# Spreading the router's weights with row groups, a third bank, and a new order of VectorE's work

## The diff under test

- `spread`: for each of the two rows of a tile one matmul per weight, with the 32 partitions of that weight as its rows and all 128 channels as its columns; the three weights go to three banks of their own. The selection matrix is one array, loaded in one transfer.
- Layer 1's result goes to the `p_v1` bank that the tile's own first convolution does not use. It waits for the sum of the preceding tile and comes before the pooling; a tile's first convolution waits for the residual of the preceding tile.
- VectorE: the third product of a tile is done at the start of the next tile; the sum comes behind the router operations; the residual is that of the same tile's layer 1.
- Five differences and sums of the router's comparisons go to GpSimd (`rank`).

```diff
-        sel = [sb(f"sel{m}", [P, QU, P], F16) for m in range(1, N_OPS)]
+        sel = sb("sel", [P, QU, P], F16)
-        p_l1 = pb("p_l1", [P, QT, W])
-        p_w = [pb(f"p_w{j}", [P, QT, W]) for j in range(2)]
+        p_w = [None] + [pb(f"p_w{m}", [P, QT, W]) for m in range(1, N_OPS)]
+        def l1_bank(j):
+            return p_v1[(j + 1) % 2]
...
# VectorE, router_stages: the five operations on diff1 and diff2 go out, and in their place
                 dve.wait_ge(exp_done, g + 1)
+                dve.wait_ge(rank_ready, g + 1)
...
# VectorE, step
-                order = (("residual", "router", "router", "sum", "router", "router", "sum", "early", "product",
-                          "product", "router", "product", "router", "late", "x"),
-                         ("residual", "router", "router", "sum", "router", "router", "sum", "router", "product",
-                          "mid1", "router", "router", "product", "late1", "product", "x"))
+                order = (("pooled",) + ("router",) * 4 + ("sum", "first", "x", "product", "sum", "early", "product",
+                                                          "residual"),
+                         ("pooled", "start1") + ("router",) * 7 + ("sum", "x", "mid1", "product", "sum", "product",
+                                                                   "residual", "late1"))
-                    streams = dict(sum=sum_stages(k - 1), residual=residual(k - LAG * TU - 1),
-                                   product=product_stages(k), x=x_stage(s + STAT_AHEAD, t))
+                    streams = dict(sum=sum_stages(k - 1), residual=residual(k - LAG * TU),
+                                   product=product_stages(k), pooled=pooled_product(k - 1), x=x_stage(s + STAT_AHEAD, t))
...
# GpSimd
+            def rank(g):
+                s = Order(pool, rank_step, g, 4)
+                pool.wait_ge(router_step, g * ROUTER_STEPS + BEATS_STEP)
+                s.mark(nc.gpsimd.tensor_tensor(diff1[:], beats1[:, 1:N_OPS + 1, :], beats1[:, 0:N_OPS, :],
+                                               ALU.subtract))
+                s.mark(nc.gpsimd.tensor_tensor(diff2[:], beats2[:, 2:N_OPS + 2, :], beats2[:, 0:N_OPS, :],
+                                               ALU.subtract))
+                s.wait()
+                s.mark(nc.gpsimd.tensor_tensor(diff1[:], diff1[:], diff2[:], ALU.add))
+                s.wait()
+                s.mark(nc.gpsimd.tensor_tensor(diff2[:], beats3[:, 3:N_OPS + 3, :], beats3[:, 0:N_OPS, :],
+                                               ALU.subtract))
+                s.wait()
+                nc.gpsimd.tensor_tensor(diff1[:], diff1[:], diff2[:], ALU.add).then_inc(rank_ready, 1)
...
             def step(s):
                 for t in range(TU):
+                    k = s * TU + t
+                    if 0 <= k - 1 < G * TU:
+                        add_pooled(k - 1)
+                    if t == 0 and has(s + 2):
+                        rank(s + 2)
                     if has(s + SPLIT0):
                         low_part(0, s + SPLIT0, t)
                     if has(s):
-                        add_weighted(s * TU + t)
+                        add_dilated(k)
                     for tile in split1_tiles(s, t):
                         low_part(1, s - LAG + SPLIT1, tile)
...
# TensorE
-            def spread(n, u, t, ops):
-                k = n * NT + u * TU + t
-                need(pe, rw_ready, 3 * k + ops[-1] - 2)
-                for m in ops:
-                    for g in range(QT):
-                        for b in range(B4):
-                            last = mm(p_w[spread_bank(t, m)][b * C:b * C + C, g, :],
-                                      sel[m - 1][:, t * QT + g, b * C:b * C + C], w_row[:], start=True, stop=True)
-                    last.then_inc(pw_ready, 1)
+            def spread(n, u, t):
+                need(pe, rw_ready, 3 * (n * NT + u * TU + t))
+                for g in range(QT):
+                    for m in range(1, N_OPS):
+                        rows = slice(m * K_OP, (m + 1) * K_OP)
+                        last = mm(p_w[m][:, g, :], sel[rows, t * QT + g, :], w_row[rows, :], start=True, stop=True)
+                        if g == QT - 1:
+                            last.then_inc(pw_ready, 1)
...
-                        spread(n, u, t, (1, 2))
+                        spread(n, u, t)
...
                         need(pe, out0_ready, k - 1)
+                        need(pe, out_ready, k - LAG * TU)
                         vertical(p_v1[t], w_v1, 0, u, t).then_inc(v1_psum, 1)
...
-                        spread(n, u, t, (3,))
...
+                    if runs1:
+                        v = (u - LAG) % NU
+                        if t == 0:
+                            pe.wait_ge(seams_in[1][v % 2], seams_count(n + (u - LAG) // NU, v))
+                        need(pe, out_ready, k - LAG * TU - 1)
+                        if live or k <= G * TU:
+                            need(pe, out0_ready, k)
+                        vertical(l1_bank(t), w_l1, 1, v, t).then_inc(l1_psum, 1)
                     if runs0:
                         need(pe, pool_weighted, k)
                         pooled(u, t).then_inc(pool_psum, 1)
```

More of the change, by code:

```diff
@@ L45 @@
 TURN = 4
+ROUTER_STEPS, BEATS_STEP = 12, 4
 X_TILES = 3
@@ L170, in build @@
         router_step = sem("router_step")
+        rank_step = sem("rank_step")
+        rank_ready = sem("rank_ready")
         exp_in = sem("exp_in")
@@ L200, in build @@
                   (stage_sw, [w_sw[:, p_, :] for p_ in (HI, LO)])]
-        N_TAPS = 3 * len(vertical_taps()) + B4 + N_OPS - 1
-        small = [(avg_sb[:], avg), (idn[:], ident),
+        N_TAPS = 3 * len(vertical_taps()) + B4
+        small = [(avg_sb[:], avg), (idn[:], ident), (sel[:].rearrange("p q m -> p (q m)"), select),
                  (w_pool[:, 0, :], vpool), (gb1_sb[:], gb1), (gw2_sb[:], gw2t), (gb2_sb[:], gb2), (sb_sb[:], sb_),
@@ L267, in close @@
                 assert self.k == self.per, (self.k, self.per)
-        def spread_bank(t, m):
-            return (3 * t + m - 1) % 2
+        def l1_bank(j):
+            return p_v1[(j + 1) % 2]
         X_END = 2 * NU - STAT_AHEAD
@@ L306, in _ @@
                 sp.dma_start(dst, src).then_inc(consts_in, 16)
[L308 to L311, removed]
+            sp.wait_ge(stage_zero, 1)
             for k, b, kh in vertical_taps():
@@ L407, in x_stats @@
                     src = xs[i % X_TILES][:]
+                if u == 0 and t == 0:
+                    need(dve, mean_in[0], n)
                 nc.vector.bn_stats(bst[0][:, u * TU + t, :], src.rearrange("p q w -> p (q w)")).then_inc(bst_step[0], 1)
             nc.vector.memset(flat[:, 0:starts[-1]], 0.0).then_inc(stage_zero, 1)
-            for m in range(1, N_OPS):
-                nc.vector.memset(sel[m - 1][:], 0.0).then_inc(stage_zero, 1)
             init = Order(dve, init_step, 0, 30)
@@ L520, in router_stages @@
                 n, u = place(g)
-                s = Order(dve, router_step, g, 17)
+                s = Order(dve, router_step, g, ROUTER_STEPS)
                 dve.wait_ge(logits_ready, g + 1)
@@ L535, in router_stages @@
                 s.wait()
[L536 to L539, removed]
                 s.mark(nc.vector.tensor_tensor(top[:, 0, :], top[:, 0, :], top[:, 1, :], ALU.max))
@@ L542, in router_stages @@
                 s.wait()
-                s.mark(nc.vector.tensor_tensor(diff1[:], diff1[:], diff2[:], ALU.add))
                 peak = top[:, 0:1, :].to_broadcast([P, N_OPS, XCOLS])
@@ L606, in residual @@
                     dve.wait_ge(l1_psum, j + 1)
-                    nc.vector.scalar_tensor_tensor(dst, p_l1[:], 1.0 / (X_SCALE * W_SCALE), dst, ALU.mult,
+                    nc.vector.scalar_tensor_tensor(dst, l1_bank(j)[:], 1.0 / (X_SCALE * W_SCALE), dst, ALU.mult,
                                                    ALU.add).then_inc(out_ready, 1)
@@ L626, in product_stages, with pooled_product @@
                 yield True
-                if live:
+            def pooled_product(k):
+                if 0 <= k < G * TU:
                     dve.wait_ge(pool_psum, k + 1)
@@ L648, in ends @@
                     x_ends[n], x_gates[n] = finish_stats(0, n), gate(n)
-                    stages.update(early=x_ends[n], late=x_ends[n])
+                    stages.update(first=x_ends[n], start1=x_ends[n])
                 if x_event(s, 1) is not None:
-                    stages.update(late=x_ends[x_event(s, 1)], late1=x_ends[x_event(s, 1)])
+                    stages.update(start1=x_ends[x_event(s, 1)], late1=x_ends[x_event(s, 1)])
                 if x_event(s, 2) is not None:
@@ L654, in ends @@
                 if x_event(s, 3) is not None:
-                    stages.update(late=x_gates[x_event(s, 3)])
+                    stages.update(start1=x_gates[x_event(s, 3)])
                 if out0_event(s) is not None:
@@ L658, in ends @@
```

(16 more changed lines are left out.)

## What the kernel has to compute

```python
n0 = group_norm(x)                       # 16 groups of 2 channels, per sample
glog   = relu(mean(n0) @ gw1.T + gb1) @ gw2.T + gb2
logits = glog[:, :, None, None] + conv1x1(n0, sw) + sb      # 4 numbers per pixel
w = softmax(logits); w = w * top2_mask(w); w = w / sum(w)   # 4 weights per pixel
x = x + ( n0 * w[0] + conv3x3(n0, k1, kb1) * w[1]           # layer 0
        + conv3x3(n0, k2, kb2, dilation=2) * w[2] + avgpool3x3(n0) * w[3] )
x = x + conv3x3(group_norm(x), l1w, l1b)                    # layer 1
```

## The kernel as it stood

| | before |
|---|---|
| median of 3 runs | 4611.33 us (4607.89 to 4613.11) |
| the profiled execution's own time, its span | 4600.95 us, 4599.1 us |
| TensorE busy (matmul) | 4355.5 us, 95% |
| TensorE weight loads | 2449.8 us, 53% |
| VectorE busy | 4052.6 us, 88% |
| ScalarE busy | 2889.8 us, 63% |
| GpSimd busy | 2421.2 us, 53% |
| chain that ended last | TensorE 71%, VectorE 19%, issue 6% |
| granted TensorE clock, mean | 0.989 |

### Profiler output for the unedited kernel

How to read it: one execution, slowest core, us unless ns; L and a number is a source line. 1 busy time by engine, 2 the same in 40 slices (tenths; PEclk the granted TensorE clock), 3 DMA queues, 4 the chain that set the end, 5 groups by cost and what they waited for, 6 DMA issues and landing times.

```text
span 4599.1 us, 205869 instructions
## 1 busy us (share of the span) xinstructions
PE 4355.5 (95%) x86720; PEld 2449.8 (53%) x86720; DVE 4052.6 (88%) x8955; ACT 2889.8 (63%) x4719; POOL 2421.2 (53%) x2052
## 2 busy tenths in 40 slices
PE   4889999999999999999999999999999999999996
PEld 2545555555555545555555555555655555555552
DVE  7999989889898988998989898899998999888861
ACT  3566666666666666666666666666666666666654
POOL 2545555555555545555555555555555555555542
PEclk9999999999999999999999999999999999999999
DMA  6668889898898888888888898888888888887865
GB/s 191 160 152 231 240 223 241 222 240 240 228 236 229 232 216 227 239 233 227 227 235 235 219 239 211 236 230 229 239 220 237 231 236 237 232 211 198 213 164 172
DMA packets 350701, 1018.55 MB, mean 221 GB/s; under 512 B 74608, under 2 KB 93264, under 8 KB 349776
## 3 DMA queue, kind: packets, MB, share of 16 engines
q1 hardware_dynamic: 349776, 1005.30, 82.8%
HBM read 257.38 MB, written 134.22 MB: 85 GB/s over the span
## 4 chain that ended last, share of the span: by engine, by line
PE 71%; DVE 19%; issue 6%; SPq 1%; DMA 1%; ACT 1%; POOL 1%; DVEq 0%; ACTq 0%; POOLq 0%
PE p_l L898 17%; PE p_dil L908 17%; PE p_v L898 16%; PE p_pool L918 11%; PE p_w L889 6%; PE p_misc L870 2%; DVE beats L531 2%; DVE image L591 2%; DVE bst L408 2%; DVE p_v L618 2%; DVE image L607 1%; DVE rw L624 1%; DMA seams<-norm 1%; DVE rw L630 1%; DVE diff L552 1%
## 5 line engine op out<-in xcount | busy, mean ns | idle before, releaser
L801 POOL TENSOR_TENSOR norm<-scaled,norm 128x512 f16<-128x512 f32 x1024 | 1136.8, 1110 | 1823.8 <-ACT norm L722 1823.8
L759 ACT ACTIVATE rw<-p_w 128x512 f32<-128x512 f32 x1536 | 869.7, 595 | 1471.0 <-PE p_w L889 1426.3
L898 PE MATMUL p_l<-norm,w_l 128*32 128x512 f16 x9216 | 1101.1, 381 | 43.5 <-DVE image L607 22.0
L908 PE MATMUL p_dil<-dil_wins,w_v 128*32 128x512 f16 x18432 | 1117.5, 383 | 9.7 <-issue 9.7
L898 PE MATMUL p_l<-seams,w_l 128*32 128x512 f16 x9216 | 1104.0, 381 | 7.2 <-issue 7.2
L898 PE MATMUL p_v<-seams,w_v 128*32 128x512 f16 x9216 | 1102.8, 381 | 3.3 <-issue 3.3
L898 PE MATMUL p_v<-norm,w_v 128*32 128x512 f16 x9216 | 1100.0, 381 | 5.4 <-issue 5.3
L712 ACT ACTIVATE scaled<-image,coef 128x512 f32<-128x512 f32 x1024 | 829.4, 810 | 109.7 <-POOL norm L801 69.6
L722 ACT ACTIVATE norm<-image,coef 128x512 f16<-128x512 f32 x1024 | 824.8, 805 | 6.0 <-DMA seams<-norm 4.9
L808 POOL TENSOR_TENSOR base<-base,rw 128x512 f32<-128x512 f32 x512 | 662.3, 1294 | 252.8 <-DVE rw L624 252.5
L918 PE MATMUL p_pool<-seams,w_pool 128*32 128x512 f16 x6144 | 766.5, 381 | 1.1 <-issue 1.1
(11 more groups left out here) (90 smaller groups left out, 5655.2 us busy)
## 6 DMA issues: line engine op xcount, KB each, us to landing
seams<-norm SPq DMA_DIRECT2D x832, 325.0 KB, 5.5
dil_wins<-norm SPq DMA_DIRECT2D x1856, 130.0 KB, 3.5
image<-in_x SPq DMA_DIRECT2D x256, 512.0 KB, 5.8
out_y<-image SPq DMA_DIRECT2D x256, 512.0 KB, 3.9
xs<-in_x SPq DMA_DIRECT2D x468, 256.0 KB, 6.1
seams<-norm SPq DMA_DIRECT2D x192, 260.0 KB, 4.4
dil_wins<-norm SPq DMA_DIRECT2D x192, 97.5 KB, 2.9
seams<-norm SPq DMA_DIRECT2D x192, 65.0 KB, 4.1
```

What stands on the lines that cost most here:

```text
L759: nc.scalar.activation(rw[m][:], p_w[spread_bank(k % TU, m)][:], ACT.Copy, scale=UNSCALE[m]).then_inc(rw_ready, 1)
L801: nc.gpsimd.tensor_tensor(dst[:, :, LO, :], scaled[layer][:], dst[:, :, HI, :], ALU.subtract).then_inc(lo_ready[layer], 1)
L898: last = mm(dst[b * C:b * C + C, :, :], weights[:, kw, wp, tap * C:tap * C + C], rows, start=m == 0, stop=m == len(todo) - 1)
L908: last = mm(p_dil[b * C:b * C + C, :, :], w_v2[:, kw, wp, C * (b // 2):C * (b // 2) + C], win[:, (EVEN, ODD)[b % 2], t * QT:t * QT + QT, x ...
```

## Expected

TensorE, busy 95% of the span, was taken as the bound: 4611 us less 185 for the spreads, less 20 for ScalarE's copies, plus 10 for layer 1's waits gave about 4415 us, between 4300 and 4540.

## On the chip

New time over old: 1.0100, so slower.

| | before | after |
|---|---|---|
| median of four runs each, side by side | 4612.22 us (4607.89 to 4619.19) | 4655.41 us (4651.67 to 4659.22) |
| ratio, 95% interval | | 1.0100 (1.0081 to 1.0118) |
| the profiled execution's own time, its span | 4600.95, 4599.1 us | 4659.22, 4657.3 us |

The account below looks back on a forecast made before the run.

Parts of the forecast that it names:

- I put that sum at about 4.0 us after the tile's start, where TensorE has ... 4.2 us: Before layer 1: preceding tile's sum ends at about 4.0 us against 4.2 us cover; tight every second tile, 5 to 10 us lost.
- The spreads: On TensorE: 24 matmuls become six, 0.66 us falls to 0.3 us; saves about 0.36 us a tile, 185 us in all.
- The spreads' wait for ScalarE's copies: On TensorE: the third bank can remove this wait, 46 us in 15 waits; 20 us counted as saved.
- The strongest way to the other side: Spreads run one after another, saving nothing; layer 1 waits 0.4 us 256 times: about 4710 us; chance of slower 0.11.
- VectorE's relief: VectorE loses five differences to GpSimd, going from 4053 us towards 3550, some coming back as contention; not the next bound.

## Afterwards

### Why the prediction was wrong

**The main cause.** The forecast was 4415 us, and the kernel took 4655 us instead of 4612. Layer 1's convolution got one new tie and lost the time that used to cover it and its old one: it now writes a bank that the preceding tile's sum must have read, and it comes ahead of the pooling. TensorE stood some 268 us before it, 184 us for the sum and 84 us for its seam copies, where it had waited 42 us before; that is more than the spreads' shorter time gave. With the sum put ahead of router work in both tiles and the copies of the dilated windows issued first, and nothing else altered, the kernel took 4486.5 us.

**The step that failed: "I put that sum at about 4.0 us after the tile's start, where TensorE has ... 4.2 us".** "That sum" is VectorE's sum of the preceding tile, which frees the bank that layer 1 writes. The form of the argument was right, and so was the tile in which it would be tight, the second of each unit; the forecast put the loss there at 5 to 10 us. Measured, 230 of 238 second tiles waited, median 0.42 us, 115 us in all. VectorE's and GpSimd's timeline of such a tile after the change:

```profile
2549.56 0.69 DVE L621 TENSOR_TENSOR rw<-p_pool,rw 128x512 f32<-128x512 f32 x1 [0.61 <-PE p_pool L932]
2550.16 0.56 DVE L545 SCALAR_TENSOR_TENSOR expo<-diff,expo 128x128 f32<-128x128 f32 x1
2550.76 1.19 DVE L548 TENSOR_TENSOR top<-expo 128x64 f32<-128x64 f32 x1
2551.98 0.19 DVE L553 TENSOR_TENSOR top<-top 128x32 f32<-128x32 f32 x1
...
2553.18 0.29 DVE L569 TENSOR_TENSOR w_px<-logit,w_px 128x128 f16<-128x128 f32 x1
2553.39 0.68 DVE L579 TENSOR_TENSOR image<-p_v,base 128x512 f32<-128x512 f32 x1
```

```profile
2549.49 1.09 POOL L792 TENSOR_TENSOR norm<-scaled,norm 128x512 f16<-128x512 f32 x1
2550.54 1.32 POOL L821 TENSOR_TENSOR base<-base,rw 128x512 f32<-128x512 f32 x1
```

VectorE is not behind: it waited 0.61 us for the pooling. From there a chain runs: third product, seven router operations, sum, ended at 2554.07, 4.6 us after the spread began at 2549.44 (the median of the second tiles is 4.55 us). TensorE was free at 2553.68, after 4.24 us. So the cover was sized rightly and the chain was not. One operation is long enough to make the difference: `L548` on 64 elements a partition takes 1.19 us, and 0.23 us in each of the 33 of its 256 cases in which no GpSimd instruction runs beside it. It ends where GpSimd's addition ends (2551.95 and 2551.86). That addition is started by the third product, which now opens the tile, so the two meet in nearly every second tile, in 223 of 256. The forecast does not say which lengths it added; the mean lengths that the nine operations of the chain had before the change make 3.97 us, and in that trace this one took 0.71 us in the mean, as against 1.10 us now. The Trainium skill, "SBUF — State Buffer", section "Who interferes with whom", says that a VectorE instruction with two SBUF inputs contends with a GpSimd instruction that reads SBUF, and calls the pair of ports that they share an exclusive lock; the trace agrees, with these 1.19 against 0.23 us. That the sum stood behind router operations is shown by the run that moved it ahead of five of them: 115 us of waits became 0.2 us, though 58 us came back in the first tile, and the time fell by 50 to 55 us only. What share of it GpSimd's addition has was only read from the trace, and no run took it away.

**What the forecast left out: the order of layer 1 and pooling.** It looked at the sum alone and put the seams at nothing. Layer 1 moved 1.3 us ahead, the pooling's length, and with the pooling as the last work of a unit SyncE's copies, which wait for it, start some 2 us later, behind layer 1's 1.95 us. So layer 1's seams lost slack at both ends. With the copies of the dilated windows put first, which wait for the dilated convolution only, the kernel took 4579.5 us, 73 to 76 us less.

It also left out the sums of the first tile, 69 us in 23 waits. Most of that, 55 us, lies in one unit of each sample, where no router operation is the cause: VectorE itself waits 4 us for GpSimd's addition, which there stands behind two of GpSimd's own operations that waited for ScalarE. One such place in the kernel after:

```profile
2597.38 1.09 POOL L792 TENSOR_TENSOR norm<-scaled,norm 128x512 f16<-128x512 f32 x1 [1.76 <-ACT norm L713]
2598.42 1.26 POOL L821 TENSOR_TENSOR base<-base,rw 128x512 f32<-128x512 f32 x1
```

```profile
2599.79 0.69 DVE L579 TENSOR_TENSOR image<-p_v,base 128x512 f32<-128x512 f32 x1 [4.02 <-POOL base L821]
```

**The spreads: right, and over-sized.** The forecast was 0.36 us a tile, 185 us, from spreads of 0.3 us. The spreads went from 0.66 to 0.32 us, but the last round of the pooling, which now stands ahead of them, is 0.1 us longer (1.41 against 1.31 us). By the medians of all steps with the waits left out, a unit's work on TensorE went from 16.58 to 16.04 us: 0.27 us a tile, 138 us. The spreads' wait for ScalarE's copies fell by 41 us, where the forecast counted 20. Against these 179 us stand the some 226 us by which TensorE waited longer before layer 1; that leaves a loss of some 47 us, and the two profiled executions differ by 58 us. Put back alone in the changed kernel the old spreads cost 42 to 47 us; put back where layer 1 waits much less, in the kernel of 4486.5 us, they cost 98 to 102 us. A gain on the busiest engine counts only where that engine does not wait for another right behind it.

**The strongest way to the other side** was named as spreads that run one after another, and layer 1 waiting 0.4 us in every second tile. The first did not happen; the second did, nearly to the number, and with the seams and the first tiles it was enough to lose the spreads' gain.

**VectorE's relief.** The forecast let it fall towards 3550 us; it fell from 4053 to 3908 us. The five operations that left had 558 us in the trace of before, so 413 us of that did not show. Some 235 us are in the rows of the router's operations that stay: several became much longer, because they now run beside GpSimd's instructions more often (the comparison on 64 elements in 203 of its 256 cases, before in 62; there it takes 1.2 us, otherwise 0.21), though the comparison on 96 elements fell from 873 to 447 ns. The rest is that VectorE's records overlap each other less in time (they add up to 4572 us before and 4241 us after); why was not followed. Lines of after, of router operations that stay on VectorE (count, busy us, mean ns, idle before), and one of the five that are now GpSimd's:

```profile
L548 DVE TENSOR_TENSOR top<-expo 128x64 f32<-128x64 f32 x256 | 280.5, 1096 | 8.8
L530 DVE TENSOR_TENSOR beats<-logit 128x64 f32<-128x64 f32 x256 | 259.1, 1012 | 0.0
...
L535 DVE TENSOR_TENSOR top<-top 128x32 f32<-128x32 f32 x256 | 103.0, 402 | 8.8
```

```profile
L805 POOL TENSOR_TENSOR diff<-beats 128x128 f32<-128x128 f32 x256 | 117.5, 459 | 20.1
```

Before, the same three took 711, 441 and 178 ns:

```profile
L560 DVE TENSOR_TENSOR top<-expo 128x64 f32<-128x64 f32 x256 | 182.0, 711 | 8.8
...
L531 DVE TENSOR_TENSOR beats<-logit 128x64 f32<-128x64 f32 x256 | 112.8, 441 | 0.0
...
L540 DVE TENSOR_TENSOR top<-top 128x32 f32<-128x32 f32 x256 | 45.6, 178 | 0.0
```

The two costliest operations that went, 713 and 544 ns, were half or more waiting too, by the 275 ns that a like one of the five took; part of that wait passed to operations that stay. VectorE's busy time as a whole did not set the pace: in the kernel that took 4486.5 us it is as high, 3921 us.

**What stays open.** The five operations were never put back on VectorE, so what their move is worth by itself is not known. No run took the third bank away or put layer 1 back behind the pooling. Even in the fastest run layer 1 still starts late in first tiles, some 80 us for sums, mostly the 4 us in one unit of each sample, and some 45 us for other reasons, 32 us of them in units with a matmul of the statistics in between; no run tried to remove this.

### What to carry to other kernels

When a result is put into a bank that another engine has yet to read, write down the chain that frees the bank, from its first release to its last, with the operations' lengths as they are beside the other engines' work, and compare it with the cover at that place; a chain that fits by 0.2 us does not fit. Moving a step forward on the busiest engine also moves forward the deadline of all that feeds it, and moving another to the end delays all that waits for it: both sides have to be looked up, the queue of transfers as well. And a saving on that engine is only worth what is left after its next wait: the same spreads were worth 45 us in front of a wait and 100 us with most of that wait gone.

### What the runs showed of the hardware

- Six matmuls of 32 rows, 128 columns and 256 elements in three row groups and banks go through in 0.32 us, the change of shape behind them included, as against 24 of 128 rows by 32 columns in 0.66 us. The Trainium skill, "TensorE: Matmul & The Clock Gate", section "Part 3: Packing small matmuls — row/col tiling", states that tiles in different row groups run concurrently; this agrees with it.
- The round before a change of shape is about 0.1 us longer: the pooling took 1.31 us ahead of matmuls of its own shape and 1.41 us ahead of the spreads.
- A VectorE operation with two inputs in SBUF that takes 0.23 us alone took a mean of 1.23 us in the 220 of its 256 cases in which it ran beside GpSimd's addition of 1.30 us and no other instruction there, while those of VectorE's operations that read a PSUM bank kept their lengths (the first product 746 ns before and 741 ns after).
- The transfers of a unit occupy SyncE's queue for over 10 us of a unit of 17 us, so its order bears on what is late: the kernel gained 73 to 76 us when the copies of the dilated windows went first. Its timeline in a plain unit after:

```profile
2557.71 2.00 SPq L334 DMA_DIRECT2D seams<-norm  x2
2559.74 5.79 SPq L334 DMA_DIRECT2D dil_wins<-norm  x8
2565.57 0.59 SPq L370 DMA_DIRECT2D out_y<-image  x1
...
2566.69 1.41 SPq L381 DMA_DIRECT2D xs<-in_x  x2
2568.19 7.21 SPq L334 DMA_DIRECT2D seams<-norm  x4
```

The last row joins layer 1's two copies with the two of the next unit's step; layer 1's are issued 10.5 us after the step began.
